# Two engine programs run in two turns, the first of which jumps over its work

**Profiler page.** One profiled execution on the slowest core, in us unless ns is written; L12 is line 12 of the kernel. 1 busy time (PEld: TensorE's weight loads), 2 busy tenths in 40 slices (PEclk: granted clock), 3 DMA queues, 4 the chain that ended last, 5 costly groups with the idle time before them and its releaser, 6 DMA issues. The chain is left out here.

```text
span 209.6 us, 3520 instructions
## 1 busy us (share of the span) xinstructions
PE 157.7 (75%) x1484; PEld 141.6 (68%) x1484; DVE 138.5 (66%) x198; ACT 20.4 (10%) x38; POOL 13.2 (6%) x29
## 2 busy tenths in 40 slices
PE   0795595799999394987949195864939587599973
PEld 0485594699999383876939185754938477499972
DVE  2611189999999591937649192765829285599994
ACT  2060287200000000000000000000000000000043
POOL 6000000000110101010010101010110500000000
PEclk9996589699999878596999979997996969789999
DMA  7999999999999999999999999999999898999991
GB/s 209 275 288 263 247 203 231 207 210 224 207 230 207 230 203 234 195 242 195 231 203 234 199 219 219 215 224 207 231 199 238 191 246 191 209 215 207 212 239 35
DMA packets 4070, 45.42 MB, mean 217 GB/s; under 512 B 608, under 2 KB 992, under 8 KB 1888
## 3 DMA queue, kind: packets, MB, share of 16 engines
q0 software_dynamic: 3344, 41.95, 94.2%
q1 hardware_dynamic: 720, 3.39, 4.3%
HBM read 86.76 MB, written 0.52 MB: 416 GB/s over the span
## 5 line engine op out<-in xcount | busy, mean ns | idle before, releaser
L402 DVE TENSOR_TENSOR seen<-seen,ring 128x2560 uint32<-128x2560 uint32 x30 | 84.7, 2822 | 43.6 <-DMA ring<-x_stream 43.1
L489 PE MATMUL acts<-w_parts,ring 128*128 128x193 bf16 x1008 | 94.6, 255 | 1.8 <-SPq L200 1.7
L489 PEld LDWEIGHTS acts<-w_parts,ring 128*128 128x128 bf16 x1008 | 90.8, 101 | 3.5 <-SPq L200 2.3
L489 PE MATMUL dirgen<-w_parts,ring 128*128 128x193 bf16 (+1 forms) x304 | 41.1, 292 | 36.9 <-DMA ring<-x_stream 20.2
L489 PEld LDWEIGHTS dirgen<-w_parts,ring 128*128 128x128 bf16 (+1 forms) x304 | 31.1, 113 | 45.9 <-DMA ring<-x_stream 21.2
L291 ACT ACTIVATE junk<-ring,minus_one 128x1536 bf16<-128x1536 uint16 (+1 forms) x2 | 2.3, 1148 | 163.1 <-DMA ring<-x_stream 163.1
L226 POOL DMA_DIRECT2D ring<-x_stream x14 | 7.6, 546 | 132.0 <-DVE seen L402 84.9
L519 PE MATMUL acts<-lin_block,w 128*128 128x128 f32 x26 | 5.2, 352 | 4.5 <-DMA w<-w_pairs 4.5
L364 DVE TENSOR_REDUCE sums_dg<-dirgen 128x128 f32<-128x384 f32 x16 | 8.6, 537 | 0.0
L351 DVE TENSOR_TENSOR w_rest<-acts,w_parts 128x512 f32<-128x512 f32 (+1 forms) x4 | 2.4, 592 | 9.1 <-ACT w_parts L278 8.8
L519 PEld LDWEIGHTS acts<-lin_block,w 128*128 128x128 f32 x26 | 4.7, 264 | 4.7 <-DMA w<-w_pairs 4.7
(11 more groups left out here) (58 smaller groups left out, 69.5 us busy)
## 6 DMA issues: line engine op xcount, KB each, us to landing
ring<-x_stream POOLq DMA_DIRECT2D x14, 2560.0 KB, 38.6
ring<-x_stream POOLq DMA_DIRECT2D x2, 1280.0 KB, 38.0
w<-w_pairs SPq DMA_DIRECT2D x1, 2048.0 KB, 21.3
ring<-x_stream POOLq DMA_DIRECT2D x2, 640.0 KB, 34.8
ring<-x_stream POOLq DMA_DIRECT2D x2, 384.0 KB, 35.7
w<-w_pairs SPq DMA_DIRECT2D x1, 576.0 KB, 3.7
out<-out_sb SPq DMA_DIRECT2D x1, 480.0 KB, 6.0
ring<-x_stream POOLq DMA_DIRECT2D x1, 256.0 KB, 37.6
```

Of the source, the lines that this page charges most:

```text
L402: nc.vector.tensor_tensor(seen[:, :], seen[:, :], ring[:, n % RING, :].bitcast(U32), ALU.bitwise_or).then_inc(checked, 1)
L489: return nc.tensor.matmul(region[:, t, 0:MOVING], entries, w_parts[rows, slot, 0:MOVING], start=start, stop=False, skip_group_check=True)
```

**Timings so far.**

| what | before |
|---|---|
| median of 3 runs | 211.40 us |
| the profiled execution | 211.41 us, its span 209.6 us |
| TensorE busy (matmuls) | 157.7 us, 75% |
| VectorE busy | 138.5 us, 66% |
| ScalarE, GpSimd busy | 20.4 us, 13.2 us |
| HBM read | 86.76 MB, 416 GB/s over the span |
| loads of the stream | 14 blocks of 2560 KB (bytes as landed), the last two blocks in smaller parts |
| loads of the weights | 2048 KB and 576 KB |
| granted TensorE clock, mean | 0.892 |

**Computes.**

```python
def _multihot_emb(idx_int, W):
    x = idx_int.astype(jnp.float32)
    emb = jnp.einsum('bv,ev->be', x, W)
    return emb / jnp.sum(x, axis=1, keepdims=True)
rate_emb = emb_rate[rate_idx]
genre_emb = _multihot_emb(genre_idx, W_genre)
director_emb = _multihot_emb(director_idx, W_director)
actors_emb = _multihot_emb(actors_idx, W_actor)
feats = jnp.concatenate((rate_emb, genre_emb, director_emb, actors_emb), axis=1)
return jnp.einsum('bf,ef->be', feats, W_lin) + b_lin
```

**Modification.** TensorE's and VectorE's programs are wrapped in a loop of two turns; every piece of work stands under a condition that holds in the second turn only. TensorE's loop over the rounds takes one turn in the first pass, and four in the second; its four blocks have a condition each. VectorE's block groups 1 to 12 of 16, written out one after another before, become a loop of three turns with four groups each, with the group's number held in registers (waits and the places in `out_sb` and `rate_terms` are computed from it). Groups 0, 13, 14 and 15 stay written out. GpSimd, ScalarE and SyncE are as before, and so are the operations on data and their order. The diff, cut where lines are only indented:

```diff
@@ VectorE @@
             dve.sem_inc(wide_merged, 1)
-            nc.vector.memset(lin_block[:, :, :], 0.0).then_inc(blocks_zeroed, 1)
...
+
+            with dve.Fori(0, 2) as turn:
+                with dve.If(turn == 1):
+                    nc.vector.memset(lin_block[:, :, :], 0.0).then_inc(blocks_zeroed, 1)
...
+                    def add_dirgen(q, b, first=False):
+                        at = slice(q, q + 1) if isinstance(q, int) else bass.ds(q, 1)
+                        dve.wait_ge(dg_mm, q + 1)
+                        if not first:
+                            dve.wait_ge(dg_merged, 2 * q + DG_AHEAD)
+                        summed_up(dg[b % 2], slice(0, 2), inv_dg[:, :, :], sums_dg[:, :, :], dg_inverted, dg_summed)
...
+                    def add_act(q, b, first=False):
+                        at = slice(q, q + 1) if isinstance(q, int) else bass.ds(q, 1)
...
+                    def check(q, b, s, lap):
+                        slot = (SLABS * b + s) % RING
+                        if isinstance(q, int) and q == NB - 2 and s == 0:
+                            dve.wait_ge(slab_landed[0], 16)
+                        else:
+                            dve.wait_ge(landed[b % ROUND_BLOCKS], 16 * lap + 16)
...
+                        nc.vector.tensor_tensor(seen[:, :], seen[:, :], ring[:, slot, :].bitcast(U32), ALU.bitwise_or).then_inc(checked, 1)
-            for q in range(NB - 1):
-                check(2 * q)
-                if q >= 1:
-                    add_act(q - 1)
-                add_dirgen(q)
-                check(2 * q + 1)
...
+                    check(0, 0, 0, 0)
+                    add_dirgen(0, 0, True)
+                    check(0, 0, 1, 0)
+
+                LOOPED = (NB - 2) // ROUND_BLOCKS
+                with dve.Fori(0, turn * (LOOPED - 1) + 1) as i:
+                    with dve.If(turn == 1):
+                        for b in range(1, ROUND_BLOCKS + 1):
+                            q, lap = dve.snap(i * ROUND_BLOCKS + b), i + b // ROUND_BLOCKS
+                            check(q, b, 0, lap)
+                            if b == 1:
+                                before = dve.snap(i * ROUND_BLOCKS)
+                            add_act(before, b - 1)
+                            add_dirgen(q, b)
+                            check(q, b, 1, lap)
+                            before = q
+                with dve.If(turn == 1):
+                    for q in range(LOOPED * ROUND_BLOCKS + 1, NB - 1):
+                        check(q, q, 0, q // ROUND_BLOCKS)
+                        add_act(q - 1, q - 1)
+                        add_dirgen(q, q)
+                        check(q, q, 1, q // ROUND_BLOCKS)
...
@@ TensorE @@
-            pe.wait_ge(small_landed, 16)
...
-            with pe.Fori(0, ROUNDS) as i:
-                for b in range(ROUND_BLOCKS):
-                    q = i * ROUND_BLOCKS + b
...
+            with pe.Fori(0, 2) as turn:
+                with pe.If(turn == 1):
+                    pe.wait_ge(small_landed, 16)
...
+                with pe.Fori(0, turn * (ROUNDS - 1) + 1) as i:
+                    for b in range(ROUND_BLOCKS):
+                        with pe.If(turn == 1):
+                            q = i * ROUND_BLOCKS + b
...
```

More of the change, by code:

```diff
@@ L320, in _ @@
[L320 to L327, removed]
@@ L328, in _ @@
[L328 to L402, removed]
@@ L435, in _ @@
-            dve.wait_ge(last_landed[1], 16)
-            nc.vector.tensor_tensor(gathered, words(1, 0), words(1, 1), ALU.bitwise_or).then_inc(parts_step, 1)
-            dve.wait_ge(parts_step, 1)
-            nc.vector.tensor_tensor(gathered, gathered, words(1, 2), ALU.bitwise_or).then_inc(parts_step, 1)
-            dve.wait_ge(last_landed[2], 16)
-            for i in range(2):
-                dve.wait_ge(parts_step, i + 2)
-                nc.vector.tensor_tensor(gathered, gathered, words(2, i), ALU.bitwise_or).then_inc(parts_step, 1)
@@ L443, in _, with group_lo, summed_up, words @@
-            dve.wait_ge(last_landed[4], 16 * ROUNDS)
-            dve.wait_ge(parts_step, 4)
-            nc.vector.tensor_tensor(gathered, gathered, words(4, 0), ALU.bitwise_or).then_inc(parts_step, 1)
-            add_act(NB - 1)
-            dve.wait_ge(verdict_mm, 1)
-            nc.vector.tensor_scalar(wide[:, :], spare[0][0:1, 0, 0:1], 0.0, None, ALU.is_gt).then_inc(verdict, 1)
+            with dve.Fori(0, 2) as turn:
+                with dve.If(turn == 1):
+                    nc.vector.memset(lin_block[:, :, :], 0.0).then_inc(blocks_zeroed, 1)
+                    nc.vector.memset(hots[:, :, :], 1.0).then_inc(rate_step, 1)
+                    nc.vector.memset(minus_one[:, :], -float(ONE_BITS))
+                    nc.vector.memset(ones_f[:, :], 1.0)
+                    nc.vector.memset(w_parts[:, :, ONES:ONES + 1], 1.0).then_inc(constants, 1)
+                    dve.wait_ge(rate_step, 2)
+                    nc.vector.tensor_scalar(identity[:, :], steps[:, :], 0.0, None, ALU.is_equal).then_inc(identity_ready, 1)
+                    dve.wait_ge(small_landed, 16)
+                    nc.vector.tensor_copy(rate_f[:, :], rate_i).then_inc(rate_step, 1)
+                    dve.wait_ge(rate_step, 3)
+                    nc.vector.tensor_scalar(rate_wrap[:, :], rate_f[:, :], 0.0, float(RATES), ALU.is_lt, ALU.mult).then_inc(rate_step, 1)
+                    dve.wait_ge(rate_step, 4)
+                    nc.vector.tensor_tensor(rate_f[:, :], rate_f[:, :], rate_wrap[:, :], ALU.add).then_inc(rate_step, 1)
+                    dve.wait_ge(rate_step, 5)
+                    nc.vector.tensor_scalar(rate_wrap[:, :], rate_f[:, :], 0.0, float(RATES - 1), ALU.max, ALU.min).then_inc(rate_step, 1)
+                    dve.wait_ge(rate_step, 6)
+                    for r in range(RATES):
+                        hot = nc.vector.tensor_scalar(hots[:, :, r], rate_wrap[:, :], float(r), None, ALU.is_equal)
+                    hot.then_inc(hots_ready, 1)
+                    dve.wait_ge(constants, 1)
+                    for g, slot in enumerate((W_DIRTAIL, W_STREAM + SHARED, W_GENRE)):
+                        counting = nc.vector.tensor_copy(w_parts[:, slot, ONES:ONES + 1], counted[:, g, :])
+                    counting.then_inc(constants, 1)
+                    nc.vector.memset(seen[:, :], 0).then_inc(zeroed, 1)
+                    def group_lo(i):
+                        lo, hi = GROUPS[i]
+                        dve.wait_ge(mid_done, i + 1)
+                        nc.vector.tensor_tensor(w_parts[:, lo:hi, 2 * E:3 * E], w_rest[:, i % 2, 0:hi - lo, :], w_parts[:, lo:hi, E:2 * E],
+                                                ALU.subtract).then_inc(lo_done, 1)
+                    dve.wait_ge(table_mm, 1)
+                    nc.vector.tensor_copy(rate_table[0:RATES], spare[0][0:RATES, 0, 0:E]).then_inc(table_ready, 1)
+                    for i, (lo, hi) in enumerate(GROUPS):
+                        dve.wait_ge(hi_done, i + 1)
+                        if i >= 2:
+                            dve.wait_ge(lo_done, i - 1)
+                        nc.vector.tensor_tensor(w_rest[:, i % 2, 0:hi - lo, :], product_banks[i % BANKS][:, 0:hi - lo, :], w_parts[:, lo:hi, 0:E],
+                                                ALU.subtract).then_inc(rest_done, 1)
+                        if i >= 1:
+                            group_lo(i - 1)
+                    group_lo(len(GROUPS) - 1)
+                    dve.wait_ge(tail_landed, 16)
+                    dve.wait_ge(zeroed, 1)
+                    seen_tail = seen[0:1, 0:BATCH // 2]
+                    nc.vector.tensor_tensor(seen_tail, seen_tail, tail_bf[:, :].bitcast(U32), ALU.bitwise_or).then_inc(zeroed, 1)
+                    def summed_up(region, tiles, inv, sums, inverted, summed):
+                        nc.vector.reciprocal(inv, region[:, tiles, ONES:ONES + 1]).then_inc(inverted, 1)
+                        nc.vector.tensor_reduce(sums, region[:, tiles, 0:3 * E].rearrange("p t (k e) -> p t e k", k=3),
+                                                AX_X, ALU.add).then_inc(summed, 1)
+                    def add_dirgen(q, b, first=False):
[4 more added lines that the diff above has]
+                        summed_up(dg[b % 2], slice(0, 2), inv_dg[:, :, :], sums_dg[:, :, :], dg_inverted, dg_summed)
+                        dve.wait_ge(dg_inverted, q + 1)
+                        dve.wait_ge(dg_summed, q + 1)
+                        if first:
+                            dve.wait_ge(rate_ready, 1)
+                        nc.vector.scalar_tensor_tensor(out_sb[:, at, :], sums_dg[:, 0:1, :], inv_dg[:, 0, :], rate_terms[:, at, :],
+                                                       ALU.mult, ALU.add).then_inc(dg_merged, 1)
+                        dve.wait_ge(dg_merged, 2 * q + DG_AHEAD + 1)
+                        nc.vector.scalar_tensor_tensor(out_sb[:, at, :], sums_dg[:, 1:2, :], inv_dg[:, 1, :], out_sb[:, at, :],
```

(198 more changed lines are left out.)

**Outcome.** The kernel now needs 1.4% more time.

| what | before | after |
|---|---|---|
| median | 211.40 us (211.35 to 211.59) | 214.31 us (214.16 to 214.69) |
| the profiled execution's span | 209.6 us | 212.7 us |
| TensorE, VectorE busy | 157.7, 138.5 us | 157.2, 138.4 us |
| mean granted TensorE clock | 0.892 | 0.898 |

The ratio is 1.014 with a 95% interval of 1.0124 to 1.0156: the change costs 2.9 us. The engines do the same work in the same busy time, so the loss is one of waiting.

A forecast was written before the change was run, and what follows sets the result against it. The prediction took the stream of entries to bound the kernel, with the late start hidden; 211.4 us plus 0.1 us for loop-end branches gave 211.5 us, 8 times in 10 between 210.5 and 213.0 us.

The forecast's parts named there:

- the stream of loads bounds the kernel: Whole kernel: the stream of entries sets the time, one queue keeping the sixteen DMA engines busy for 94.2% of the span.
- the price of a jump: First turn, about seven jumps on TensorE and four on VectorE: guessed 1 to 2 us each, start 4 to 14 us later.
- the 19 us that were reckoned as hidden: TensorE's late start: some 9 us hidden at once and about 10 us more by loads the DMA engines still have.
- the stream would never run dry: DMA stream after the late start: the lateness is hidden, so the engines always have loads to move.
- some 9 us: TensorE's start: lateness hidden by the first matmul's wait until 5.03 us and 4.52 us idle for weights at 23.10 us.
- about 10 us: First reload, issued at 46.84 us: further lateness hidden, as 13.35 MB of loads keep the DMA engines going until about 57 us.
- a stall of some 6 us: Opposite danger: jumps of 3.7 us each, 26 us on TensorE less 19 hidden, stall the stream; slower given 0.32.
- VectorE's turns and loop would not matter: VectorE, 66% busy, waits for the stream; its about four jumps before the first useful instruction add nothing to the sum.
- shorter VectorE code might take load off one DMA engine: Faster rival: 0.07 MB of code on one DMA engine, a third less ends the stream 1 us earlier, 210.4 us; faster 0.27.
- the end of the program would cost about 0.1 us more: After the last landing at 206.10 us: only loop-end branches come in, some 0.1 us.

**Why the prediction was wrong.**

The prediction said no change, 211.5 us; the time is 214.31 us. The main cause: in its first turn TensorE needs until 22.72 us to get past its own work, against a first matmul at 5.03 us before, so the first freed part of the ring is loaded again at 58.62 us instead of 46.84 us, by which time the stream of loads, which sets the kernel's end, has run dry: from 57.75 to 59.75 us the DMA engines move 0 GB/s. The kernel before with nothing but its first TensorE matmul held back to 22.77 us took 214.63 us, the same loss.

- That the stream of loads bounds the kernel and that TensorE and VectorE work in its shadow was right: the last load lands 3.1 us later, and the span is 3.1 us longer, with the busy times of both engines unchanged to 0.5 us.
- The step that failed is the price of a jump. It was guessed at 1 to 2 us, for about seven jumps on TensorE, so 14 us at most, which the 19 us that were reckoned as hidden would have covered. Measured, TensorE needed 22.72 us before its first matmul, 17.7 us later than before. With one jump over all of TensorE's work, instead of one at the start and one at each of four blocks, the first matmul came at 9.50 us and the time was 211.54 us: 13.2 us for four conditions, 3.3 us each. The guess was set below the one duration that the prediction had at hand, a load of 172.5 KB that took 3.7 us to land. That duration would have been near the truth, but by luck: no run ties a jump to that load.
- From this followed the claim that the stream would never run dry. What hides a late start was mapped rightly, and the two terms missed in opposite directions. At the start 10.9 us were hidden, where "some 9 us" were reckoned: the 5.03 us that the first matmul had waited for its load anyhow, and 5.8 us up to the weights (17.7 us late before, 11.85 us after), where the wait of 4.52 us for the weights and one of 1.16 us for VectorE fell away. The full ring hid 8.7 us, where about 10 us were reckoned; the changed kernel and the one with two turns on TensorE alone give the same 8.7 us. The queued loads did run out near 57 us, as reckoned, but a reload that is issued only then comes too late: the one issued at 58.62 us moved its first data after 59.75 us. The two terms together are 19.6 us against 19, so with the measured 22.7 us the prediction's own sum would have given a loss of 3.7 us of stream, where 3.1 us were measured; that the two misses nearly cancel is luck.
- With jumps of 3.7 us the prediction reckoned a stall of some 6 us (26 less 19 is 7 by its round figures) and named it as the danger, but gave it too little weight: its range ended at 213.0 us.
- That VectorE's turns and loop would not matter was right. Alone they gave 211.66 us, a ratio of 1.0009 (1.0000 to 1.0019), with VectorE beginning at 6.30 us instead of 1.00 us and each of its groups 0.15 us longer.
- That shorter VectorE code might take load off one DMA engine and end the stream sooner did not happen: over the whole span the row of one instruction queue reads 4 packets and 0.07 MB before and after, and VectorE's change alone made nothing faster (211.66 against 211.52 us).
- That the end of the program would cost about 0.1 us more is neither shown nor refuted: it is 3.5 us from the last landing to the end in both.

**What to carry to other kernels.**

A producer that keeps a queue full hides a late consumer only as long as the queue lasts. To price a late start, follow it to the first buffer that is freed, and compare that time, and the time that a new load needs to begin, with the time at which the loads already queued run out; here 11.8 us of lateness met 8.7 us of stock, and the rest was lost for good, since the stream moved 215 GB/s behind the hole with and without the change. A pass over code that does no work is not free: count the places it jumps to, and put one condition around all of the work rather than one around each part; here that brought the first matmul from 22.72 to 9.50 us, and the time to that of the kernel before.

**What the runs showed of the hardware.**

A program that only jumped over its work was slow. TensorE's first turn, one condition at the start, one at each of four blocks and the way back, delayed the first matmul to 22.72 us; with one condition and the way back it came at 9.50 us. VectorE, with three conditions and the way back, began at 6.41 us instead of 1.00 us, so some 1.35 us for each of the four, less than half of TensorE's 3.3 us. Why the two engines differ was not isolated: VectorE's program is shorter, and its turn was over by 6.4 us, while TensorE's jumps went on beside the stream at full rate (over 200 GB/s).

Part of what TensorE fetched can be seen. These are the rows of the instruction queues (packets, MB, share of sixteen engines) in the first 22.7 us, of the kernel before and then of the kernel after:

```profile
q8 instruction: 1, 0.02, 0.3%
```

```profile
q8 instruction: 3, 0.05, 0.8%
q14 instruction: 2, 0.02, 0.2%
```

Over the whole span queue q8 has 4 packets in both kernels, but in the changed one three of them fall into the stretch in which TensorE only jumps. With two turns on TensorE alone there are three as well, with two turns on VectorE alone one, and with nothing but TensorE's first matmul held back none. There is not a packet for each jump, so what a single jump waits for stays open.

The Trainium skill, "Runtime: NRT & Kernel Launch", section "Instruction fetch mechanics", says that a taken branch to code outside the pages at hand has to fetch the target's page by DMA before anything runs. By that rule the delay grows with the number of far jumps, and the 22.72 and 9.50 us agree.
